# New instruction orders on all engines of an RWKV-7 and mixture-of-experts kernel, with one more experts' unit in step 9

### Which function is being tuned?

```python
xn = _layernorm(x)                       # x: (2, 2048, 256)
# time mix: r, w, k, v, a, g from six mixed inputs, then over the tokens
S = S * dt[:, :, None, :] + sa[..., None] * bt[:, :, None, :] + vt[..., None] * kt[:, :, None, :]   # sa = S @ a
y = jnp.einsum('bhij,bhj->bhi', S, rt)
s = (group_norm(y) + bonus) * g @ oW.T
# experts
inter = xn @ wi.T + bi + (xn @ lora_A[e].T) @ lora_B[e].T
out  += gate_e * (relu(inter) @ wo.T + bo)
result = x + s * silu(out)
```

### What does the change do?

The order of calls inside `history`, `own_front`, `experts_step` and `last_step` is replaced on all engines. No call's own code changes. The number of `keep_clock` calls falls from two to one in each of steps 2 to 6 and from three to two in steps 7 and 8. Of experts' unit 6, `lora`, `diff`, `down`, `relu` and `hidden` move from step 10 to step 9. Shown: most of TensorE in `own_front`, its `keep_clock` calls in `history`, unit 6 and the end of the last step, and pieces of GpSimd and VectorE.

```diff
 (TensorE, history)
                 if rec:
-                    keep_clock(1, w["oW"], FB_)
-                if step in LN_STEP:
-                    xt_(LN_STEP[step][-1])
-                if chain:
-                    chain_inc(7)
-                if rec:
-                    keep_clock(1, w["oW"], ZB)
...
                     chain_sa(0)
+                if rec:
+                    keep_clock(1, w["oW"], FB_)
+                if chain:
                     chain_inc(0)
 (TensorE, own_front)
                 if rec_own:
+                    behind(bonus_)
+                chain_p(0)
+                if rec_own:
                     behind(diag)
-                chain_p(0)
-                keep_clock(1, w["oW"], ZB)
+                keep_clock(1, w["oW"], FB_)
                 from_values(1)
                 chain_sa(0)
                 gram(0, rec_own)
+                mix(True)
+                if step - 1 in UNITS:
+                    down(UNITS[step - 1])
                 if rec_own:
                     gram_own(0)
-                mix(True)
-                keep_clock(1, w["oW"], ZB)
                 chain_inc(0)
                 miu(0)
                 gram(1, rec_own)
+                chain_p(1)
+                keep_clock(1, w["oW"], DOWN)
+                from_values(2)
+                chain_sa(1)
...
-                keep_clock(1, w["oW"], DOWN)
-                own_g_B()
+                v_(1)
                 chain_inc(7)
 (TensorE, experts_step)
+                lora(6)
+                gram_own(4)
+                chain_p(6)
+                inv_off(2)
+                diff(6)
...
+                y_state(7)
+                down(6)
 (TensorE, last_step)
-                lora(6)
...
-                diff(6)
...
                 y_after(7)
                 o_(0, 1)
-                down(6)
                 down(7)
                 zt_(1, 0)
                 o_(1, 0)
 (GpSimd, own_front)
                 next_tot(0)
+                next_tot(1)
                 scale_bk(0)
+                scale_bk(1)
+                decay(1)
                 mixed(1)
-                decay(1)
                 decay(2)
-                scale_bk(1)
+                scale_bk(2)
                 decay(3)
-                next_tot(1)
-                scale_bk(2)
 (VectorE, last_step)
-                hidden(6)
```

More of the change, by code:

```diff
@@ L695, in history @@
                     chain_p(0)
+                if step == 1:
+                    xt_(0)
                 if rec:
                     gram(0, False)
-                if step == 1:
-                    xt_(0)
                 if chain:
@@ L718, in history @@
                 if chain:
[L719 to L722, removed]
-                if chain:
                     chain_inc(1)
+                    chain_p(2)
                 if rec:
@@ L727, in history @@
                 if chain:
-                    chain_p(2)
                     from_values(3)
                     chain_sa(2)
-                    chain_inc(2)
                 if rec:
                     inv_x(1)
+                if chain:
+                    chain_inc(2)
                 if front:
@@ L737, in history @@
                     chain_p(3)
+                if rec:
+                    gram(3, False)
+                if chain:
                     from_values(4)
@@ L741, in history @@
                     inv_off(1)
+                if front:
+                    kW(0)
+                if rec:
+                    inv_x(2)
                 if chain:
                     chain_inc(3)
-                if rec:
[L745 to L749, removed]
                 if front:
@@ L752, in history @@
                 if chain:
+                    chain_p(4)
+                if rec:
+                    gram(4, False)
+                if chain:
                     from_values(5)
-                if rec:
-                    inv_x(2)
-                if chain:
                     chain_sa(4)
@@ L759, in history @@
                     kW(1)
+                if step == 1:
+                    wait_loaded(pe, 2)
+                if front:
+                    wk_B()
                 if chain:
@@ L763, in history @@
                     inv_off(2)
-                if step == 1:
-                    wait_loaded(pe, 2)
+                    keys_to_tokens(0)
+                if chain:
+                    chain_p(5)
                 if front:
-                    wk_B()
+                    a_B()
                 if rec:
@@ L785, in history @@
                     v_(0)
-                    norm()
-                if step in UNITS:
-                    lora(UNITS[step])
+                if len(LN_STEP.get(step, [])) == 2:
+                    xt_(LN_STEP[step][0])
                 if chain:
@@ L791, in history @@
                 if rec:
-                    inv_x(4)
-                if step - 1 in UNITS:
-                    down(UNITS[step - 1])
+                    inv_off(3)
+                if front:
+                    norm()
                 if chain:
                     chain_p(6)
+                if step == 3:
+                    xmt_(1)
+                if step == 2:
+                    xmt_(0)
+                if step in UNITS:
+                    base(UNITS[step], 1)
                 if rec:
-                    keys_to_tokens(0)
-                    inv_off(4)
+                    inv_x(4)
                 if chain:
@@ L803, in history @@
                 if step in UNITS:
-                    diff(UNITS[step])
+                    lora(UNITS[step])
+                if step in LN_STEP:
+                    xt_(LN_STEP[step][-1])
                 if chain:
                     chain_inc(6)
[L807 to L812, removed]
+                if rec:
+                    inv_off(4)
+                if step - 1 in UNITS:
+                    down(UNITS[step - 1])
+                if step in UNITS:
+                    diff(UNITS[step])
                 if chain:
@@ L831, in history @@
                     route(ROUTE_STEP[step])
+                if chain:
+                    chain_inc(7)
             def own_front(step, rec_own):
                 if rec_own:
+                    behind(bonus_)
+                chain_p(0)
+                if rec_own:
                     behind(diag)
-                chain_p(0)
-                keep_clock(1, w["oW"], ZB)
+                keep_clock(1, w["oW"], FB_)
                 from_values(1)
@@ L847, in own_front @@
                 gram(1, rec_own)
+                chain_p(1)
+                keep_clock(1, w["oW"], DOWN)
+                from_values(2)
+                chain_sa(1)
                 if rec_own:
                     gram_own(1)
[L850 to L854, removed]
-                miu(1)
[L856 to L860, removed]
+                miu(2)
+                chain_inc(1)
+                miu(1)
                 chain_p(2)
-                kW(0)
+                gram(2, rec_own)
                 from_values(3)
                 chain_sa(2)
+                if rec_own:
+                    gram_own(2)
+                kW(0)
                 chain_inc(2)
                 wk_A()
-                gram(2, rec_own)
-                if rec_own:
-                    gram_own(2)
+                gram(3, rec_own)
                 chain_p(3)
-                inv_off(1)
                 kW(1)
-                inv_x(2)
+                inv_x(1)
                 from_values(4)
@@ L876, in own_front @@
                 wk_B()
+                inv_off(1)
                 chain_inc(3)
-                inv_off(2)
+                inv_x(2)
                 chain_p(4)
-                gram(3, rec_own)
                 if rec_own:
                     gram_own(3)
+                a_B()
+                own_g_A()
+                inv_off(2)
                 from_values(5)
                 chain_sa(4)
-                a_B()
-                v_(0)
+                norm()
+                gram(4, rec_own)
                 chain_inc(4)
-                gram(4, rec_own)
+                own_r()
+                chain_p(5)
                 if rec_own:
                     gram_own(4)
-                chain_p(5)
-                v_(1)
-                norm()
+                inv_x(3)
                 from_values(6)
-                inv_x(3)
                 chain_sa(5)
-                own_g_A()
+                own_g_B()
+                inv_off(3)
                 chain_inc(5)
-                inv_off(3)
+                keys_to_tokens(0)
                 chain_p(6)
@@ L924, in experts_step @@
                 chain_inc(0)
-                gram(0, True)
+                lora(4)
+                chain_p(1)
+                y_state(1)
                 gram_own(0)
-                base(4, 1)
+                from_values(2)
+                chain_sa(1)
+                chain_inc(1)
+                y_values(0)
+                diff(4)
+                chain_p(2)
```

(202 more changed lines are left out.)

359 lines of the change are left out of this document (167 added, 192 removed).

### What does the profiler show before the change?

How to read it: one execution, slowest core, us unless ns; L and a number is a source line. 1 busy time by engine, 2 the same in 40 slices (tenths; PEclk the granted TensorE clock), 3 DMA queues, 4 the chain that set the end, 5 groups by cost and what they waited for, 6 DMA issues and landing times.

```text
span 414.8 us, 21434 instructions; the slowest of 8 cores (409.3 to 414.8 us)
## 1 busy us (share of the span) xinstructions
PE 356.9 (86%) x9508; PEld 260.5 (63%) x9508; DVE 256.2 (62%) x599; ACT 164.4 (40%) x411; POOL 148.2 (36%) x184
## 2 busy tenths in 40 slices
PE   7687699799988998998889999978698687888994
PEld 5455467567666776776667667746476565665673
DVE  4647999857786776558454885947355242235364
ACT  3353547425633741554045326621254120213341
POOL 1203443632363276227422555314452224210311
PEclk9886989959999997999599999989988776998997
DMA  7960100112011111111110111011110111101101
GB/s 171 310 196 20 34 4 14 28 25 49 18 24 26 26 24 24 24 25 26 24 24 14 25 27 25 14 25 27 25 26 11 28 25 23 29 21 25 26 19 39
DMA packets 39564, 16.26 MB, mean 39 GB/s; under 512 B 35184, under 2 KB 37552, under 8 KB 39216
## 3 DMA queue, kind: packets, MB, share of 16 engines
q1 hardware_dynamic: 39040, 14.43, 14.0%
q10 hardware_dynamic: 432, 0.46, 0.4%
HBM read 7.52 MB, written 0.52 MB: 19 GB/s over the span
## 4 chain that ended last, share of the span: by engine, by line
PE 81%; issue 9%; DVE 6%; ACT 4%; ACTq 0%
PE ps L541 9%; PE ps L644 6%; PE ps L442 5%; PE ps L359 4%; PE ps L585 4%; PE ps L366 4%; PE ps L419 4%; PE ps L597 4%; PE ps L385 4%; PE ps L315 4%; PE ps L472 3%; PE ps L567 3%; PE ps L431 3%; PE ps L558 3%; PE ps L458 2%
## 5 line engine op out<-in xcount | busy, mean ns | idle before, releaser
L1536 POOL TENSOR_TENSOR bk<-bk,tot 128x512 f32<-128x512 f32 x40 | 53.2, 1329 | 56.0 <-PE ps L541 55.8
L1543 POOL TENSOR_TENSOR dec<-state,tot_chunk 128x128 f32<-128x128 f32 x63 | 31.7, 503 | 112.4 <-DVE state L1915 112.4
L1107 ACT ACTIVATE pp<-ps 128x64 f32<-128x64 f32 x64 | 14.2, 223 | 101.3 <-PE ps L585 101.3
L541 PE MATMUL ps<-bk,ar 64*32 64x32 f32 x3200 | 41.9, 203 | 13.9 <-issue 11.8
L1915 DVE TENSOR_TENSOR state<-dec,ps 128x128 f32<-128x128 f32 x63 | 17.9, 285 | 53.1 <-PE ps L644 52.4
L541 PEld LDWEIGHTS ps<-bk,ar 64*32 64x32 f32 x3200 | 36.4, 114 | 21.4 <-issue 15.7
L1860 DVE COPY_PREDICATED gq<-c_mask_g,ps 128x256 f32<-128x256 int32 (+1 forms) x40 | 25.8, 646 | 25.9 <-PE ps L541 25.6
L1104 ACT ACT_TABLE_LOAD x30 | 38.5, 1283 | 0.5
L1872 DVE TENSOR_TENSOR ar<-ar,tot 128x256 f32<-128x256 f32 (+1 forms) x40 | 31.0, 776 | 8.8 <-PE ps L541 8.8
L1738 DVE SCALAR_TENSOR_TENSOR mtmp<-ps,prm,dx 128x256 f32<-128x256 f32 x72 | 30.0, 474 | 7.4 <-PE ps L419 7.3
L1107 ACT ACTIVATE zs<-ps 128x64 f32<-128x64 f32 x64 | 14.2, 222 | 40.2 <-PE ps L610 40.1
(11 more groups left out here) (172 smaller groups left out, 804.2 us busy)
## 6 DMA issues: line engine op xcount, KB each, us to landing
bkt<-key_tokens SPq DMA_DIRECT2D x256, 16.0 KB, 1.9
zv<-v_tokens SPq DMA_DIRECT2D x128, 16.0 KB
x_in<-x SPq DMA_DIRECT2D x5, 256.0 KB, 3.6
w_wi<-w_wi_dram SPq DMA_DIRECT2D x1, 1024.0 KB, 8.4
w_wo<-w_wo_dram SPq DMA_DIRECT2D x1, 1024.0 KB, 11.6
x_own<-x SPq DMA_DIRECT2D x2, 256.0 KB, 7.0
w_lora_B<-w_lora_B_dram SPq DMA_DIRECT2D x1, 512.0 KB, 9.8
gate<-gate_tokens SPq DMA_DIRECT2D x32, 16.0 KB, 1.8
```

Source lines behind the costliest of these rows:

```text
L541: last = mm(packed(dst, 1 << l), a[half(h), q, g, h // 2, t], left(bk[half(h), :, g, h // 2, t], 1 << l), start=True, stop=True)
L1107: return nc.scalar.activation(dst, src, f, **scaling)
L1536: tt(v, v, d, ALU.mult).then_inc(S("bk_scaled"), 1)
L1543: tt(dec[:, :, :], state[:, :, :], tot_chunk[steps["chain"] % 2][:, g, :, j].unsqueeze(2).to_broadcast([128, 2, N]), ALU.mult).then_inc(S( ...
```

### What were the times without the change?

| | before |
|---|---|
| time, median of 3 runs | 418.56 us (416.35 to 420.45) |
| profiled execution | 416.64 us, span of its slowest core 414.8 us |
| spans of the 8 cores | 409.3 to 414.8 us |
| granted TensorE clock, die 0 / die 1 | 0.903 / 0.915 |
| TensorE matmul busy | 356.9 us (86%) |
| VectorE busy | 256.2 us (62%) |
| ScalarE busy | 164.4 us (40%) |
| GpSimd busy | 148.2 us (36%) |
| chain of waits, by engine | TensorE 81%, issue 9%, VectorE 6%, ScalarE 4% |

### Faster or slower?

The edit saved 3.4% of the run time.

| | before | after |
|---|---|---|
| time, median | 418.76 us (4 executions) | 404.03 us (4 executions) |
| ratio, 95% interval | | 0.966 (0.960 to 0.972) |
| profiled execution | 416.64 us, span 414.8 us | 405.75 us, span 404.0 us |
| TensorE matmul busy, share | 356.9 us, 86% | 357.3 us, 88% |
| VectorE / ScalarE / GpSimd busy | 256.2 / 164.4 / 148.2 us | 263.6 / 152.6 / 145.3 us |

The change makes the kernel 3.4% faster, 14.3 us on 418.8 us. One of the four executions after took 427.6 us, the cores of one die at a lower granted clock than the others; the ratio leaves it out. The page after, of its slowest core: busy time, granted clock in 40 slices, the queue that carries instructions, and the chain of waits by engine.

The account below looks back on a forecast made before the run. TensorE, busy 86% of the span, was taken to set the time, with the rest of a step hanging on the loop from chain_p to state. 418.6 - 2.5 (fillers) - 1.7 (end) = 414.4 us, range 403 to 427.

Parts of the forecast that it names:

- the two terms that were priced: Seven fewer keep_clock calls in steps 2 to 8, 2.5 us; only down(7) left at the end of the last step, 1.7 us.
- seven fillers are 2.5 us: Steps 2 to 8: seven of 16 keep_clock calls go, 4.9 us in all, half counted because some stand where TensorE waits anyway.
- down(7) alone in the tail is 1.7 us less: End of last step: down(6) and down(7), one 3.47 us piece before the expert sum, become down(7) alone, saving 1.7 us.
- step 9 gains the same work as step 10 loses, apart from the end a shift: Unit 6's lora, diff and down move to step 9, which gains about what step 10 loses; no gain apart from the end.
- the moves inside a step count zero: All steps: some 300 moves of work between the same waits could not be priced, taken as zero with a wide spread.
- the orders on GpSimd and VectorE matter little: Both engines are far from full, so their new orders matter little; GpSimd's dec must only come before inc.
- The way to the other side, a lower granted clock in more stretches: TensorE waits in longer pieces; two stretches falling from clock 0.92 to 0.79 cost up to 12 us each, giving 427 us.

### Why the prediction got the direction and missed the size

The kernel went from 418.8 to 404.0 us (ratio 0.966, 0.960 to 0.972). Forecast were 414.4 us and a range of 403 to 427: faster was right and the time lies just inside the range, but the gain is 14 us where 4.2 were reckoned. The direction is in the main luck: of the two terms that were priced, only 1.7 us came as reckoned, and the gain lies in the moves that were put at zero.

**Main cause.** TensorE stands still less in the middle of its bursts of narrow matmuls. Its idle time fell by 12.2 us (mean of the eight cores), of which waits with no releaser ("issue") fell by 12.7, 23.2 to 10.5, and waits for other engines' data stayed at 31 us. These waits stand at fixed matmul records, about 127 or a multiple of that apart, and 127 records go with one 16 KB packet of the instruction queue; a block of that length run in 1.6 us is followed by a wait of some 2 us, one run in over 5 us by none. The old orders ran `gram` and `gram_own` (narrow matmuls of the doubling levels) in steps 8 and 9 as 128 narrow records in a row; the new ones put other calls between, and in all steps move the bursts against the blocks. Where it became time is mostly steps 8 and 9: 109.3 to 100.9 us, with 7.0 us of issue idle gone. TensorE was also busy 1.4 us less there, at a higher granted clock, though unit 6's matmuls had come in.

**How far this is shown.** Putting `gram` and `gram_own` together again in the new kernel made step 9 6 us longer with the same matmuls (48.4 to 54.5 us, no overlap between cores), 2.7 us of it issue idle and 2.9 us the same matmuls at a lower granted clock, and left step 8 alone at 52.1 us. Taking them apart in the old kernel removed 5.3 us of issue idle in steps 8 and 9, but waits for data grew by 6.7 us, and the ratio was 0.995 (0.988 to 1.002). So the spreading is needed in step 9 and not enough by itself: it paid only together with the other new orders. Which engine's order it needs was not tried, and which of the moves took 3.1 us of issue idle out of step 8 is not shown. That the instruction queue ends the waits is inferred, not named by the profile: from positions and spacing, and from the packets' times, as 108 of the 113 issue waits over 1 us behind record 2000 ended 1.2 to 1.8 us after a packet of that queue had ended. The Trainium skill, page "Runtime: NRT & Kernel Launch", section "Instruction fetch mechanics", says that instructions come in 16 KiB blocks of 256 over a DMA queue; the trace agrees, with 75 packets of 16 KB for 9508 matmul records and as many weight loads, 254 a packet. The same section calls the crossing of a block's end mostly hidden; here it cost 1 to 2.6 us behind blocks of narrow matmuls, and the measurement decides.

**Step "seven fillers are 2.5 us": failed.** With seven fillers added to the new kernel (16 calls instead of 9, 0.69 us each, beside the ones that are left) the ratio was 0.959 (0.949 to 0.969), no slower than without, and steps 3 to 7 took 193.5 us either way. No gain was found for the term.

**Step "down(7) alone in the tail is 1.7 us less": right.** The piece of the chain fell from 3.47 to 1.74 us; what it is worth in the time by itself was not measured.

**Step "step 9 gains the same work as step 10 loses, apart from the end a shift": failed.** Step 10 fell by 3.1 us and step 9 did not rise but fell by 3.9. With unit 6 put back into step 10, step 10 was 4.6 us longer, and step 9 was 3.4 us longer too, not shorter: 2.6 us of it are issue idle, and on four cores a wait for a DMA had moved there from step 8 (steps 8 and 9 together were 3.2 us longer). Step 9 has issue waits that wide matmuls seem to fill: they take time and few instructions. A busy share of TensorE does not say that there is no room when its idle time is a wait for instructions.

**Step "the moves inside a step count zero": failed, and it is the largest miss.** The new orders of steps 1 to 6 alone gave a ratio of 0.986 (0.980 to 0.991), those of steps 7 to 10 alone 0.981 (0.976 to 0.985). The row that would have warned was in the trace before, and the prediction does not use it: 11.8 us of idle ahead of `gram` and `gram_own` (L541) put down to issue, in eight waits of up to 2.6 us. TensorE's waits on core 0, before and after (in total, times, longest):

```profile
PE ps L541 <- issue: 11.8, 8, 2.6
```

```profile
PE ps L541 <- issue: 5.3, 5, 1.6
```

**Step "the orders on GpSimd and VectorE matter little": doubtful.** With `gram_own` moved on TensorE alone in the old kernel, TensorE waited 6.7 us longer for other engines in steps 8 and 9 and nothing was gained. No run changed the other engines' orders alone.

**The way to the other side, a lower granted clock in more stretches:** its 12 us took 37 us of work at a clock of 0.92, where the stretch with 0.92 held 33.6 us, which makes 11. It did not come in steps 8 and 9 (0.86 and 0.88 before, 0.92 and 0.95 after), but it came in the history. In steps 3 to 6 TensorE's idle time fell by 4.9 us and its busy time rose by 4.4 us, though four filler calls were gone, at a granted clock of 0.89 instead of 0.94; so 0.5 us remained of 4.9. Step 4 of core 0, before and after (length; busy us and records of TensorE, weight loads, VectorE, ScalarE, GpSimd; then the granted clock, share of DMA, GB/s):

```profile
112.83:149.04 36.21, 32.74 (x1011) 24.13 (x999) 27.04 (x64) 17.51 (x45) 17.06 (x22) 1.00 0.12 25
```

```profile
108.08:145.39 37.31, 36.35 (x1009) 26.36 (x996) 27.11 (x64) 15.68 (x44) 16.18 (x22) 0.86 0.12 26
```

Before, the clock stood at 2.4 GHz for the whole step; after, 10 us of the step ran at 1.2 GHz, and the step is longer with less idle. Why the clock fell there is open: with the fillers back step 5 had 0.95 instead of 0.88 and was 0.8 us shorter, but the granted clock of steps 3, 4 and 6 moved by 0.01 at most.

**What the change made worse.** The copy of the values is later, and five of eight cores wait 0.7 to 3.5 us for their DMA, four of them in step 8 and one in step 9, 1.3 us as a mean of the eight; one core waited 0.4 us before. The worst, core 2 of the kernel after, is shown below. In step 10 six cores now wait 0.5 to 1.2 us for the keys' DMA.

```profile
306.67 0.49 PE L579 MATMUL ps<-c_ident,bk 128*128 128x128 f32 x3
310.65 0.44 PE L597 MATMUL ps<-zv,gt 32*32 32x64 f32 x8 [3.49 <-DMA zv<-v_tokens]
```

**Open.** The 3.9 us of steps 1 and 2 (3.5 with the new orders of steps 1 to 6 alone) were not taken apart. The orders of VectorE, ScalarE and GpSimd were not tried alone. The new orders also took seven table loads of 1.28 us each off ScalarE on every core (24 instead of 31), which is most of its 11.8 us less of busy time; TensorE's waits that ScalarE ends fell by 10.3 us and those that VectorE ends rose by 9.1, and what each is worth was not tried.

### What carries over to other kernels?

Where an engine stops in the middle of a group of equal small instructions, with no releaser and at the same record on every core, count instructions and not microseconds: break up bursts of narrow matmuls with wide ones, which buy time for few instructions, and cut the groups only where the engines behind them can take the later result. Cut the trace at the program's own step boundaries before judging a stage, and compare idle time by its kind. Idle time saved is not yet time saved: look at the granted clock of the same stretch.

### What did the runs show of the hardware that was not expected?

TensorE's instructions came in packets of 16 KB, one for about 127 fp32 matmul records with their weight loads, never closer together than 3.25 us; a block of narrow records run in 1.6 us left the engine waiting for 1.8 to 2.6 us. The bursts that meet a block's end change when instructions ahead of them are added or taken away: with new orders and ten records fewer in steps 1 to 6, the wait behind record 7125 fell from 1.6 to 2.1 us to 0.05, and the unchanged code of step 8 took 54.6 us instead of 57.0. That it is the ten records which did this is inferred. Nearly all of the longer waits with no releaser (108 of 113 over 1 us) ended 1.2 to 1.8 us after a packet's end. Seven filler calls of 0.69 us each added to a TensorE that is 88% busy cost nothing that was found (ratio 0.959 with them, 0.966 without, with intervals that overlap). A new order of the same calls took seven table loads, 9 us, off ScalarE.
